# Attention positions over the partition quarters, V token-major, and a new order of the loops, in a one-core audio tower kernel

## The diff under test

The chunk's 16 positions are numbered b = 4k + r, and the query rows of position b go to partition quarter r. A score product of head quarter q and position b now sits at the tile (row quarter q, column quarter r): all sixteen tiles are used, eight in each of two halves, since the two head quarters of a half write two PSUM banks. The matrix `turn4` that spreads the relative bias is four times as wide, one block for each head quarter. The probability product runs at the tile (row quarter r, column quarter q), also in two halves, and wants V with tokens on the partitions: `v_proj` makes it so by exchanging the operands (four products of 128 columns instead of one of 512), and ScalarE copies it from PSUM where VectorE transposed it. The row numbers written beside each token are set up once, and ScalarE copies them. The two clips of the gate and of the up half are one instruction each instead of two. Functions are split into smaller ones without a change of their instructions (`add_scores` and `row_max`; `sum_exps` and `probabilities`; `add_h1` and `h1_stats`; the router's `best_two`, `one_hots`, `seen_so_far`), and all lists have a new order. In the convolution, products and cosines come one step later, and the turns back two steps later.

```
# GpSimd, loop
-staged(pool, CHUNKS, [(shift, 2), (dispatch_second, 7), (rstd, 4), (dispatch_first, 6)], 4, CHUNKS)
+staged(pool, CHUNKS, [(dispatch_second, 7), (shift, 2), (dispatch_first, 6), (rstd, 4)], 4, CHUNKS)
# ScalarE, convolution and loop
-staged(act, PAIRS, [(xt_copy, 0), (cosines, 1), (norms, 3), (wt_copy, 4)], 4, PAIRS)
+staged(act, PAIRS, [(xt_copy, 0), (cosines, 2), (wt_copy, 5), (norms, 4)], 4, PAIRS)
-def product_copies(n, s):       # four copies, one after the other
+def copy_half(n, s, h):         # the same copies, in two functions of two
...
 def at_copy(n, s):
-    act.wait_ge(pv_ps, n + 1)
+    act.wait_ge(pv_ps, 2 * n + 2)
     after(act, wo_ps, n)
-    act.activation(at.rearrange("p (g b i) -> p b g i", g=GROUPS, i=SEG), bank(3, 2).rearrange("p (b g i) -> p b g i", g=GROUPS, i=SEG),
-                   ACT.Identity, bias=bv).then_inc(at_ready, 1)
+    o = at.rearrange("p (g c r i) -> p r c g i", g=GROUPS, r=2, i=SEG)
+    for u in range(2):
+        i = act.activation(o[:, u], bank(3 + u).rearrange("p (c g i) -> p c g i", g=GROUPS, i=SEG), ACT.Identity, bias=bv)
+    i.then_inc(at_ready, 1)
+def v_copy(n, s):
+    act.wait_ge(v_ps, n + 1)
+    after(act, pv_ps, 2 * (n - 3))
+    act.activation(Vt[s], bank(4), ACT.Copy).then_inc(vt_ready, 1)
 def norm_ffn(n, s):
...
+    act.activation(xf[0][s][:, :, D], row_places(n, 0), ACT.Copy)
 def twin(n, s):
...
+    act.activation(xf[1][s][:, :, D], row_places(n, 1), ACT.Copy)
-staged(act, CHUNKS, [(product_copies, 1), (q_copy, 0), (norm_ffn, 5), (tt_copy, 7), (at_copy, 4), (weight_exp, 6), (swish_tanh, 6), (twin, 5), (xft_copy, 5), (k_copy, 0), (exps, 2)], 4, CHUNKS)
+staged(act, CHUNKS, [(copy_first, 1), (q_copy, 0), (tt_copy, 7), (weight_exp, 6), (at_copy, 4), (copy_second, 1), (norm_ffn, 5), (swish_tanh, 6), (v_copy, 3), (xft_copy, 5), (twin, 5), (k_copy, 0), (exps, 2)], 4, CHUNKS)
# TensorE, convolution and loop
-staged(pe, PAIRS, [(xt, 0), (conv, 1), (wt, 4), (setup_products, 1)], 4, PAIRS)
+staged(pe, PAIRS, [(conv, 2), (wt, 6), (xt, 0), (setup_products, 2)], 4, PAIRS)
-def ac(n, s):
...
+def ac_half(n, s, h):
+    after(pe, ar_sb, 4 * n + 2 * h)
+    for q in (2 * h, 2 * h + 1):
+        pe.matmul(bank(1 + q % 2), turn4[0:96, q * 128:(q + 1) * 128], rel_bias[0:96].unsqueeze(1).to_broadcast([96, 4, 128]),
+                  start=True, stop=False)
+    for k in range(4):
+        for r in range(QUADS):
+            b = 4 * k + r
+            for q in (2 * h, 2 * h + 1):
+                rq, rr = slice(q * SEG, (q + 1) * SEG), slice(r * SEG, (r + 1) * SEG)
+                i = pe.matmul(bank(1 + q % 2)[rr, k * 128:(k + 1) * 128], Q[s % 2][rq, b * SEG:(b + 1) * SEG],
+                              Kb[s % 2][rq, b * 128:(b + 1) * 128], start=False, stop=(k == 3), tile_position=(q * SEG, r * SEG))
+                if k == 3 and r == QUADS - 1:
+                    i.then_inc(ac_ps, 1)
 def v_proj(n, s):
...
-    pe.matmul(bank(4), w("wv"), cols(wnT, n), start=True, stop=True).then_inc(v_ps, 1)
+    for t in range(TILES):
+        i = pe.matmul(bank(4)[:, t * 128:(t + 1) * 128], cols(wnT, n * TILES + t, 128), w("wv"), start=True, stop=True)
+    i.then_inc(v_ps, 1)
-def pv(n, s):
...
+def pv_half(s, h):
+    p = PT[s % 2].rearrange("p (g c) -> p g c", g=GROUPS)
+    for k in range(4):
+        for q in range(QUADS):
+            for r in (2 * h, 2 * h + 1):
+                rq, rr = slice(q * SEG, (q + 1) * SEG), slice(r * SEG, (r + 1) * SEG)
+                c0, o0 = (4 * q + k) * SEG, (2 * k + h) * 64
+                i = pe.matmul(bank(3 + r % 2)[rq, o0:o0 + 64], Vt[s][rr, k * 128 + q * SEG:k * 128 + (q + 1) * SEG],
+                              p[rr, :, c0:c0 + SEG], start=True, stop=True, tile_position=(r * SEG, q * SEG))
+    return i
 def turn_t(n, s):
     pe.wait_ge(ts_ready, n + 1)
+    after(pe, z_added, n)
...
-staged(pe, CHUNKS, [(ac, 1), (q_proj, 0), (turn_t, 7), (pv, 4), (z_products, 7), (ranks, 6), (v_proj, 3), (wo, 4), (xft, 5), (k_proj, 0), (first_products, 5)], 4, CHUNKS)
+staged(pe, CHUNKS, [(q_proj, 0), (ac_first, 1), (turn_t, 7), (pv_first, 4), (pv_second, 4), (ranks, 6), (ac_second, 1), (z_products, 7), (v_proj, 3), (wo, 4), (xft, 5), (k_proj, 0), (first_products, 5)], 4, CHUNKS)
# VectorE, convolution and loop
-staged(dve, PAIRS, [(round_turns, 1), (stats, 2), (reduce_turns, 1), (mean_var, 2), (powers_of, 2), (residual_scale, 3), (setup_piece, 0)], 4, PAIRS)
+staged(dve, PAIRS, [(residual_scale, 4), (round_turns, 1), (stats, 2), (mean_var, 2), (powers_of, 2), (reduce_turns, 1), (setup_piece, 0)], 4, PAIRS)
-def v_turn(n, s):
-    dve.wait_ge(v_ps, n + 1)
-    after(dve, pv_ps, n - 3)
-    dve.transpose(Vt[s], bank(4)).then_inc(vt_ready, 1)
 def norm_scale(n, s):
...
-    for k in range(2):
-        dve.tensor_scalar(xf[k][s][:, :, D], cols(w("place"), n, TILES), float(ETILES * 128 + k * TOKENS), None, ALU.add)
+def clip_gate(n, s):            # clip_up: the same for the up half
+    gv, gh = halves(gc, 0)
+    dve.wait_ge(hs_ps, n + 1)
+    dve.tensor_scalar(gv, gh, clamp[:, 2 * E:2 * E + 1], nclamp[:, 2 * E:2 * E + 1], ALU.min, ALU.max).then_inc(gc_ready, 1)
-staged(dve, CHUNKS, [(sum_exps, 3), (norm_scale, 5), (router, 6), (add_scores, 2), (swiglu_a, 6), (add_z, 7), (v_turn, 3), (swiglu_b, 6), (weights_of, 6), (slots_of, 6), (add_h1, 4), (turn_p, 3)], 4, CHUNKS)
+staged(dve, CHUNKS, [(best_two, 6), (norm_scale, 5), (one_hots, 6), (sum_exps, 3), (add_scores, 2), (row_max, 2), (slots_of, 6), (clip_gate, 6), (clip_up, 6), (add_z, 7), (probabilities, 3), (add_h1, 4), (seen_so_far, 6), (h1_stats, 4), (weights_of, 6), (swiglu_b, 6), (turn_p, 3)], 4, CHUNKS)
```

More of the change, by code:

```diff
@@ L201, in build @@
         BD = [sb(f"BD{u}", GROUPS * CC) for u in range(2)]
-        turn4 = sb("turn4", 128, BF16)
+        turn4 = sb("turn4", QUADS * 128, BF16)
         rel_bias = sb("rel_bias", 128, BF16)
@@ L207, in build @@
                for u in range(4)] for k in range(2)]
+        row_place = sb("row_place", 2 * TOKT)
         xfT = sb("xfT", CC)
@@ L634, in _, with copy_first @@
             act.wait_ge(consts, 1)
-            staged(act, PAIRS, [(xt_copy, 0), (cosines, 1), (norms, 3), (wt_copy, 4)], 4, PAIRS)
-            def product_copies(n, s):
+            staged(act, PAIRS, [(xt_copy, 0), (cosines, 2), (wt_copy, 5), (norms, 4)], 4, PAIRS)
+            def copy_half(n, s, h):
+                o = AR[s % 2].rearrange("p (y j b) -> p y j b", y=2 * GROUPS, b=CB)[:, :, 1:]
+                for u in (2 * h, 2 * h + 1):
+                    act.wait_ge(ac_ps, 4 * n + u + 1)
+                    act.activation(o[:, :, :, 4 * u:4 * u + 4], bank(1 + u % 2).rearrange("p (b y j) -> p y j b", b=4, j=SEG),
+                                   ACT.Copy).then_inc(ar_sb, 1)
+            def copy_first(n, s):
                 if n >= 2:
@@ L640, in product_copies, with copy_second @@
                     act.wait_ge(bd_out, 16 * (n - 1))
[L641 to L645, removed]
+                copy_half(n, s, 0)
+            def copy_second(n, s):
+                copy_half(n, s, 1)
             def k_copy(n, s):
@@ L665, in at_copy, with row_places @@
             def at_copy(n, s):
-                act.wait_ge(pv_ps, n + 1)
+                act.wait_ge(pv_ps, 2 * n + 2)
                 after(act, wo_ps, n)
-                act.activation(at.rearrange("p (g b i) -> p b g i", g=GROUPS, i=SEG), bank(3, 2).rearrange("p (b g i) -> p b g i", g=GROUPS, i=SEG),
-                               ACT.Identity, bias=bv).then_inc(at_ready, 1)
+                o = at.rearrange("p (g c r i) -> p r c g i", g=GROUPS, r=2, i=SEG)
[6 more added lines that the diff above has]
+                act.activation(Vt[s], bank(4), ACT.Copy).then_inc(vt_ready, 1)
+            def row_places(n, k):
+                return cols(row_place[:, k * TOKT:(k + 1) * TOKT], n, TILES)
             def norm_ffn(n, s):
@@ L822, in k_proj, with ac_first, ac_second @@
                 pe.matmul(bank(4), wkp, cols(wnT, n), start=True, stop=True).then_inc(k_ps, 1)
-            def ac(n, s):
+            def ac_half(n, s, h):
[12 more added lines that the diff above has]
+                                i.then_inc(ac_ps, 1)
+            def ac_first(n, s):
                 pe.wait_ge(k_sb, n + 1)
                 pe.wait_ge(qb_ready, n + 1)
[L827 to L837, removed]
+                ac_half(n, s, 0)
+            def ac_second(n, s):
+                ac_half(n, s, 1)
             def v_proj(n, s):
@@ L841, in v_proj, with pv_first @@
                 after(pe, at_ready, n)
-                pe.matmul(bank(4), w("wv"), cols(wnT, n), start=True, stop=True).then_inc(v_ps, 1)
-            def pv(n, s):
+                for t in range(TILES):
[11 more added lines that the diff above has]
+                return i
+            def pv_first(n, s):
                 pe.wait_ge(pt_ready, n + 1)
@@ L848, in pv, with pv_second @@
                 after(pe, h1_ready, n)
[L849 to L856, removed]
```

(45 more changed lines are left out.)

## The program it belongs to

```
def _L0_tok_ref(x, kernel, bias, kernel_scale):       # K = 3, 64 -> 128 channels
    out = jax.lax.conv_general_dilated(x, kernel / kernel_scale, (1,), 'VALID', ('NWC', 'WIO', 'NWC')) + bias
    return jnp.sqrt(jnp.float32(2.0 / DOUT)) * jnp.cos(out)

def _L0_attn_ref(w, ...):                             # w: 32 x 254 x 128
    wn = _layer_norm(w, ln_gamma, ln_beta)
    q_h, k_h, v_h = jnp.split(jnp.einsum('ibd,ed->ibe', wn, Wqkv), 3, axis=-1)   # to heads n of 16
    r_k = jnp.einsum('rd,ed->re', _pos_emb(...), Wr)
    AC = jnp.einsum('ibnd,jbnd->ijbn', q_h + r_w_bias, k_h)
    BD = _rel_shift(jnp.einsum('ibnd,jnd->ijbn', q_h + r_r_bias, r_k))
    attn_prob = jax.nn.softmax((AC + BD) * scale, axis=1)
    attn_vec = jnp.einsum('ijbn,jbnd->ibnd', attn_prob, v_h)
    return w + jnp.einsum('ibe,de->ibd', attn_vec, Wo)

def _L0_ffn_ref(x, ...):                              # a shared SwiGLU and the best 2 of 16 experts
    z = swiglu5(xf @ shared_w1 + shared_b1, ...) @ shared_w2 + shared_b2
    w, idx = jax.lax.top_k(jax.nn.softmax(xf @ gate_w + gate_b), 2)
    ...
    return y + z

h = _L0_tok_ref(x, ...)
h = h + _L0_attn_ref(_layernorm(h), ...)
h = h + _L0_ffn_ref(_layernorm(h), ...)
```

## The kernel as it stood

| | before |
|---|---|
| time, median of 3 runs | 691.81 us (691.43 to 692.15) |
| the profiled execution, its time and its span | 690.82 us, 689.0 us |
| busy, share of the span: PE, DVE, ACT, POOL | 72%, 80%, 60%, 60% |
| the chain that ended last, by engine | DVE 48%, issue 19%, POOL 10%, PE 10%, DMA 7%, ACT 3% |

### Profiler output for the unedited kernel

How to read it: one execution, slowest core, us unless ns; L and a number is a source line. 1 busy time by engine, 2 the same in 40 slices (tenths; PEclk the granted TensorE clock), 3 DMA queues, 4 the chain that set the end, 5 groups by cost and what they waited for, 6 DMA issues and landing times.

```text
span 689.0 us, 21015 instructions
## 1 busy us (share of the span) xinstructions
PE 499.3 (72%) x6274; PEld 368.7 (54%) x6274; DVE 553.2 (80%) x2073; ACT 415.2 (60%) x1069; POOL 410.2 (60%) x457
## 2 busy tenths in 40 slices
PE   4777586789999999999767542787888878777000
PEld 3665344456777777777656521566666666566000
DVE  2887405569999999999999763999999999898296
ACT  4578644456666666666435323787878887777253
POOL 3688801221677777767776772566666666667354
PEclk9999778999999999999999765999999999999555
DMA  4133212332333333333311624333333333222698
GB/s 133 46 93 89 88 37 90 112 105 87 111 117 112 108 117 111 110 111 110 125 48 41 201 84 74 87 93 93 93 91 93 91 97 91 82 85 64 183 328 240
DMA packets 90723, 73.59 MB, mean 107 GB/s; under 512 B 9631, under 2 KB 77727, under 8 KB 90527
## 3 DMA queue, kind: packets, MB, share of 16 engines
q1 hardware_dynamic: 71135, 49.50, 24.4%
q0 software_dynamic: 8832, 17.93, 7.9%
q10 hardware_dynamic: 10688, 5.25, 2.8%
HBM read 36.57 MB, written 36.07 MB: 105 GB/s over the span
## 4 chain that ended last, share of the span: by engine, by line
DVE 48%; issue 19%; POOL 10%; PE 10%; DMA 7%; ACT 3%; DVEq 2%; SPq 1%; ACTq 0%; POOLq 0%
DVE bdt L1283 7%; POOL xs_d L561 5%; DVE SS L1097 4%; DVE bdt L1274 4%; DVE bdt L1287 3%; POOL bdt L539 3%; PE ps L835 2%; DVE small L1105 2%; DVE bdt L1280 2%; DVE QVP L1115 2%; DMA bdt<-ys_d 2%; DVE small L1123 2%; DVE bdt L1282 2%; DVE gc L1211 1%; DVE uc L1215 1%
## 5 line engine op out<-in xcount | busy, mean ns | idle before, releaser
L578 POOL DMA_INDIRECT ys_d<-bdt x144 | 140.5, 975 | 82.9 <-issue 56.0
L561 POOL DMA_INDIRECT xs_d<-bdt,small x128 | 136.1, 1063 | 35.9 <-issue 35.2
L714 ACT ACTIVATE bdt<-QVP 128x424 f32 x144 | 80.2, 557 | 48.1 <-issue 45.4
L549 POOL TENSOR_TENSOR SS<-SS,small 128x512 f32<-128x512 f32 x32 | 32.9, 1048 | 93.7 <-DVE small L1101 93.7
L939 PE MATMUL ps<-bdt 128*128 128x192 f32 x288 | 76.6, 349 | 0.0
L943 PE MATMUL ps<-W,bdt 128*96 128x128 f32 x144 | 45.4, 316 | 41.6 <-DVE bdt L1290 38.8
L835 PE MATMUL ps<-Kb,QVP 32*32 32x128 f32 x2048 | 71.8, 278 | 0.0
L644 ACT ACTIVATE bdt<-ps 128x512 f32<-128x512 f32 x64 | 38.1, 597 | 49.4 <-PE ps L835 49.4
L835 PEld LDWEIGHTS ps<-Kb,QVP 32*32 32x32 f32 x2048 | 53.6, 108 | 16.3 <-issue 15.9
L948 PE MATMUL ps<-bdt 128*128 128x128 f32 x288 | 57.9, 283 | 0.0
L718 ACT ACTIVATE bdt<-bdt 128x96 f32<-128x96 f32 x144 | 51.8, 360 | 10.0 <-DVE bdt L1282 10.0
(11 more groups left out here) (210 smaller groups left out, 1325.5 us busy)
## 6 DMA issues: line engine op xcount, KB each, us to landing
bdt<-xs_d SPq DMA_DIRECT2D x144, 64.5 KB
bd_d<-bdt SPq DMA_DIRECT2D x16, 528.0 KB, 3.5
BD<-bd_d SPq DMA_DIRECT2D x32, 256.0 KB
bdt<-ys_d SPq DMA_DIRECT2D x32, 256.0 KB, 3.9
res_d<-bdt SPq DMA_DIRECT2D x32, 128.0 KB, 2.2
res<-res_d SPq DMA_DIRECT2D x16, 256.0 KB, 7.9
out<-bdt ACTq DMA_DIRECT2D x16, 256.0 KB, 4.0
ys_d<-bdt POOLq DMA_INDIRECT x144, 2.3
```

The source lines that it names most:

```text
L561: pool.indirect_dma_start(out=xs_d, out_offset=bass.IndirectOffsetOnAxis(ap=sl32[s].bitcast(I32)[:, k * TILES + t:k * TILES + t + 1], axis=0),
L578: pool.indirect_dma_start(out=ys_d, out_offset=bass.IndirectOffsetOnAxis(ap=place[s].bitcast(I32), axis=0), in_=ye[s], in_offset=None).the ...
L714: act.activation(mine[s], table[:, bass.ds(c, TW)], ACT.Copy).then_inc(mine_ready, 1)
```

## Measured

Run time went down by 1.2%.

The changed kernel takes 684.36 us in the median (680.93 to 691.83, 20 runs) against 693.51 us of the kernel before in the same runs: a ratio of 0.9879, 95% interval 0.986 to 0.9897. The ratio goes by the fast runs; two of the 20, at 691.67 and 691.83 us, count as slow.

The account below looks back on a forecast made before the run. It took VectorE and TensorE, both at their limit in the attention and router loop, to bound the steady steps. 691.8 less 16.5 for the loop and 2 for the convolution was rounded to 673 us, range 661 to 684.

Parts of the forecast that it names:

- VectorE bounds the full steps of the loop: Attention and router loop: VectorE and TensorE both at their limit; after the change TensorE falls below VectorE, whose period becomes 15.6 us.
- the turn of V: VectorE in the attention and router loop: losing this 0.70 us instruction, 0.09 of it overlapped, saves 0.6 us a chunk.
- merged clips: VectorE in the loop: two clip instructions instead of four, about 0.5 against 0.77 us a pair, save 0.5 to 0.6 us.
- the row numbers: Loop: the two writes of row places go from VectorE to ScalarE, saving VectorE about 0.15 us a chunk.
- the step therefore falls to 15.6 us: Attention and router loop: the period falls from 16.9 to about 15.6 us, saving 16 to 17 us over 12 to 13 steps.
- TensorE falls below VectorE: Loop: 128 score records take 2.2 us instead of 4.3, so TensorE falls from 16.3 to some 14.3 us a chunk.
- The feared case: Loop scores: products sharing a column quarter take turns, 8.6 us a chunk, ending at about 740 us; slower given 0.13 chance.
- The convolution, 2 us forecast: Convolution, turning on GpSimd: the new order gains some 4 us at most, more lag gives part back; counted as 2 us.
- GpSimd's idle tenth: Convolution: GpSimd busy 27.32 of 30 us, so the new order can take at most some 4 us of 45.

## Afterwards

### Why the prediction was too low by 11 us

- **That VectorE bounds the full steps of the loop, and what it is relieved of: right.** Some 1.3 us a step were forecast from the turn of V (0.6), merged clips (0.5 to 0.6) and the row numbers (0.15, a term without a row behind it). With GpSimd's subtraction of the row maximum left out of the changed kernel a step in which VectorE waits for nothing is 15.64 us against 16.93 before, 1.29 less. From start to start the turn of V gave 0.63 us of this and the row numbers 0.14. The clips were taken too large: they take 0.59 us each against 0.77 for a pair, a saving of 0.37 for both. The remaining 0.15 us have no term in the forecast. They are the balance of small differences in the new order: the addition of h1 takes 0.60 us from start to start instead of 0.73 and the reciprocals 0.27 instead of 0.39 (each is now followed by an instruction that does not read its result), while a cast of the router takes 0.34 instead of 0.21.
- **That the step therefore falls to 15.6 us in the changed kernel: wrong. This is the main cause of the miss.** The forecast added up durations and left out what the new order sets side by side on VectorE and GpSimd. The slot computation is four short instructions of VectorE that give each token its row in its expert's region: an addition, a product, a reduction and a cast. The change puts it right behind the row maximum, in the 2.1 us in which GpSimd subtracts that maximum. Its product then takes 1.12 us instead of 0.29, its cast 0.58 instead of 0.17; from start to start 0.82 + 0.42 = 1.24 us a step, nearly all that VectorE was relieved of. Full steps stay at about 16.9 us.
- **The proof has two sides.** In the kernel before, moving the slot computation to that place, and nothing else, lengthened the step to 18.2 us and the kernel from 693.3 to 712.5 us. In the changed kernel, leaving the subtraction out shortened it from 684.4 to 671.4 us; in the kernel before, leaving it out gained nothing (692.7 to 695.1 us).
- **The hold-up goes both ways, so the order alone did not give the loss back.** With the slot computation moved behind the addition of z the changed kernel took 684.5 us, no less. GpSimd's sends of tokens to their experts' regions were then stretched by VectorE (0.96 us alone, 2.50 beside the addition of the scores), and GpSimd became full. Its subtraction came late and met the product again (1.17 us), VectorE waited some 0.4 us a step for GpSimd's power in the layer norm, and the step stayed at 16.8 us. The Trainium skill, page "SBUF — State Buffer", section "Who interferes with whom", states that VectorE's second port pair is shared with GpSimd, that a VectorE instruction with two SBUF inputs contends with a GpSimd instruction that reads SBUF, that a cast contends when it runs in a mode that uses both ports, and that on trn2 a `tensor_reduce` never contends. The traces agree: the product (1.12 us) and the cast (0.58) are stretched beside the subtraction, and the reduction between them stays at 0.29 us in every run. In which mode the cast ran no trace shows.
- **That TensorE falls below VectorE: right.** 128 records of score products take about 2.4 us in two halves (from 200 to 235 us, where no gap falls, 1.15 to 1.31 us each), against a forecast of 2.2 and 4.3 before; the probability product stayed at 2.25 us. The feared case, in which two tiles of one column quarter take turns, did not come. With the subtraction left out, TensorE was busy 44.68 of 50 us at a granted clock of 1.00, some 14 us a step, as forecast. In the changed kernel itself the granted clock fell to 0.92 and 0.86 in the loop's windows from 200 to 300 us, where it was 1.00; these are means over stretches at the upper level, 2.4 GHz, and short ones at the lower, 1.2 GHz. VectorE stayed full there all the same, 48.65 of 50 us from 200 to 250. In the kernel without the subtraction the clock was 1.00 and 0.97. What lowered it is open; so is whether it takes part in the two steps of 18.9 and 19.2 us in the profiled execution (from 287 to 305 us, which is most of the second of them, it was 0.81).
- **The convolution, 2 us forecast: too small.** Alone in the kernel before, its lists gave 6 us (687.3 against 693.3): GpSimd's wait for VectorE ahead of the power fell from 13.2 to 5.8 us. The forecast capped the gain at GpSimd's idle tenth in the window from 50 to 80 us; from 20 to 50 us GpSimd was busy only 23.05 of 30 us, and 26.88 with the new lists.
- So what was gained (9 us by the medians, 8 by the ratio) is mostly the convolution's: at the 6th addition of the scores the profiled execution of the full change led by 7.9 us, and with the convolution's lists alone by 7.4. The full steps, where 16.5 us were forecast, gave nothing. What the new loop adds in its first steps is not shown apart from them.
- That the changed kernel without the subtraction came so near 673 us, at 671.4, is in part chance: the convolution gave more than forecast, and its ten full steps took 16.0 us in the mean, not 15.6, since some waited for TensorE or for the relative scores that come back from DRAM.

### What to carry to other kernels

A new order of two engines' lists is not costed by adding durations: for each instruction of VectorE with two SBUF inputs, or a cast, ask what GpSimd is doing at that time, and put GpSimd's elementwise work beside VectorE's reads of PSUM and its reductions. When an instruction is longer after a change that left it as it was, look at the other engine's timeline in just that interval before anything else. And check the remedy on both engines: moving the collision can make the other engine the full one.

### What the runs showed of the hardware

VectorE's product with two SBUF inputs, 0.29 us alone, ends some 0.15 us behind the GpSimd subtraction that was running when it began (1.12 us in the changed kernel, 0.97 and 1.17 us in two other orders), and a cast of 8 columns takes 0.58 instead of 0.17 us; the reduction between them stays at 0.29 us. Clips that read PSUM take 0.47 us each with the subtraction beside them and without it. The other way round, GpSimd's indirect send of 0.96 us takes 2.50 us beside a VectorE addition with two SBUF inputs of 1.85 us, and 1.71 us beside a multiplication of 1.22 us. Eight 32x32 tiles over two row quarters, two of them to a column quarter with two PSUM banks, took 64 score records in 1.15 to 1.31 us from 200 to 235 us, where no gap fell, where four diagonal tiles took 32 in 1.07.
